# Feed-forward tiles rounded, turned and multiplied in halves, and seven x tiles quantised during cross attention

**Profiler page.** The page is one execution under the profiler, slowest core; times in us unless marked ns, Lnnn a source line. Parts: engine busy times, 40 slices in busy tenths (PEclk is TensorE's granted clock), DMA queues, the critical chain, the costliest instruction groups (busy, mean ns, idle before and its releaser), DMA issues.

```text
span 1435.1 us, 25469 instructions
## 1 busy us (share of the span) xinstructions
PE 1378.6 (96%) x8610; PEld 1090.8 (76%) x8610; DVE 1197.7 (83%) x1986; ACT 819.3 (57%) x1829; POOL 649.7 (45%) x740
## 2 busy tenths in 40 slices
PE   8999999999999999999999999979999999888895
PEld 6888888888888888888888888767777777432332
DVE  6888888888888888888888888756778889889996
ACT  6454545545545454556565556546555555687996
POOL 6634334335245334443433524252244443676663
PEclk9999999999999999999999999999999999998898
DMA  7301101101011010021012111220000003223443
GB/s 279 119 16 45 60 1 44 57 17 44 29 45 44 30 44 16 16 74 60 16 66 74 51 44 52 89 103 31 16 16 17 11 4 119 78 44 74 103 92 89
DMA packets 73285, 79.95 MB, mean 56 GB/s; under 512 B 45910, under 2 KB 46422, under 8 KB 72796
## 3 DMA queue, kind: packets, MB, share of 16 engines
q1 hardware_dynamic: 73180, 78.73, 17.8%
HBM read 59.83 MB, written 8.40 MB: 48 GB/s over the span
## 4 chain that ended last, share of the span: by engine, by line
PE 79%; DVE 11%; issue 6%; POOL 2%; ACT 1%; DMA 0%; DVEq 0%; POOLq 0%; ACTq 0%
PE psum L344 16%; PE psum L346 16%; PE psum L345 16%; PE psum L994 4%; PE psum L409 4%; PE psum L995 4%; PE psum L996 4%; PE psum L388 4%; PE psum L397 3%; PE psum L1073 2%; DVE hn L1786 2%; DVE fsmall L1792 2%; PE psum L411 2%; PE psum L386 2%; PE psum L1085 1%
## 5 line engine op out<-in xcount | busy, mean ns | idle before, releaser
L776 POOL TENSOR_TENSOR qk<-rope_a,rope_b 128x512 f32<-128x512 f32 x128 | 177.1, 1383 | 507.6 <-DVE rope_b L543 507.6
L344 PE MATMUL psum<-x_hi,w_hi 128*128 128x512 f32 x512 | 209.5, 409 | 0.9 <-DVE x_lo L484 0.9
L346 PE MATMUL psum<-x_hi,w_lo 128*128 128x512 f32 x512 | 201.0, 393 | 0.0
L345 PE MATMUL psum<-x_lo,w_hi 128*128 128x512 f32 x512 | 200.2, 391 | 0.0
L543 DVE SCALAR_TENSOR_TENSOR rope_b<-psum,qk_bias,sin 64x512 f32<-64x512 f32 x256 | 191.9, 750 | 3.8
L642 ACT ACTIVATE e<-s 128x384 f32<-128x384 f32 x128 | 66.4, 519 | 214.9 <-DVE s L524 214.9
L344 PE MATMUL psum<-w_hi,x_hi 128*128 128x256 f32 x512 | 147.5, 288 | 1.2 <-DVE v L566 1.2
L346 PE MATMUL psum<-w_hi,x_lo 128*128 128x256 f32 x512 | 144.8, 283 | 0.0
L345 PE MATMUL psum<-w_lo,x_hi 128*128 128x256 f32 x512 | 144.7, 283 | 0.0
L586 DVE TENSOR_TENSOR acc<-psum,acc 128x512 f32<-128x512 f32 x128 | 88.5, 692 | 65.8 <-PE psum L346 49.7
L656 ACT ACTIVATE e<-p 128x128 f32<-128x128 f32 x128 | 39.3, 307 | 174.9 <-DVE p L552 174.9
(11 more groups left out here) (190 smaller groups left out, 3779.6 us busy)
## 6 DMA issues: line engine op xcount, KB each, us to landing
stage<-w_self_dram SPq DMA_DIRECT2D x64, 256.0 KB, 2.9
w_raw<-w_ffn_dram SPq DMA_DIRECT2D x32, 512.0 KB, 3.6
acc<-x_dram SPq DMA_DIRECT2D x4, 1024.0 KB, 6.6
w_signs<-w_sign SPq DMA_DIRECT2D x16, 256.0 KB, 2.1
c_raw<-ctxT_dram SPq DMA_DIRECT2D x8, 512.0 KB, 3.5
xw_raw<-w_cross_dram SPq DMA_DIRECT2D x4, 1024.0 KB, 10.4
w<-w_signs SPq DMA_DIRECT2D x2, 2048.0 KB, 11.6
out_dram<-yb SPq DMA_DIRECT2D x16, 256.0 KB, 2.1
```

The lines of the kernel that those rows point to most:

```text
L344: pe.matmul(ps, ah, bh, start=n == 0, stop=False)
L345: pe.matmul(ps, ah, bl, start=False, stop=False)
L346: last = pe.matmul(ps, al, bh, start=False, stop=n == len(pairs) - 1)
L776: nc.gpsimd.tensor_tensor(qk[:, k % 2, which, :], rope_a[:, which, :], rope_b[:, which, :], ALU.add).then_inc(qk_ready, 1)
```

**Timings so far.**

| what | value |
|---|---|
| median of 3 runs | 1438.99 us (1436.25 to 1439.24) |
| the profiled execution | 1437.03 us |
| its span | 1435.1 us |
| PE, DVE, ACT, POOL busy in the span | 96%, 83%, 57%, 45% |
| DVE busy, 1346 to 1412 us of the span | 64.27 of 66 us |
| DVE busy, 1412 to 1435 us | 9.33 of 23 us |
| PE busy, 1412 to 1435 us, granted clock | 11.22 of 23 us, 0.87 |
| granted clock, 1256 to 1271 us | 0.79 |

**Computes.**

```python
x = _layernorm(x + self_attention(x))
x = _layernorm(x + cross_attention(x, ctx_2048))
x = _layernorm(x + ffn(x))

def activation_quant(x):
    scale = 127.0 / clip(max(abs(x), axis=-1, keepdims=True), EPS, None)
    return clip(round(x * scale), -128.0, 127.0) / scale

def bitlinear(x, w, b):
    return einsum('bsd,fd->bsf', activation_quant(x), weight_quant(w)) + b

def ffn(x):                                   # F = 2048
    h = gelu(bitlinear(x, w1, b1))
    h = layernorm(h, gamma, beta)
    return bitlinear(h, w2, b2)
```

**Modification.** Seven tiles of x (0 to 6) are quantised by GpSimd in the last two batches of cross attention, by the table QUANTISED, into a buffer of their own when turned (xT_ahead); none is left for the first four steps of the feed-forward loop. Tile 14 is rounded and cut by ScalarE in two halves of 1024 columns. Of tile 15 ScalarE does the first half and VectorE the second (last_half). Both tiles are turned by two transfers each and TensorE waits for each half by itself. The last tile is normalised by VectorE (norm_last) with a subtraction and a multiplication, in place of a small GpSimd operation and ScalarE's norm_y. The semaphore x1_kept is gone, and the three loads of rows count on one semaphore.

```diff
+        kept_xT = sb("kept_xT", [P, 7, CH, P], BF16)
...
+        QUANTISED = {(LAST - 1, 2): (0,), (LAST - 1, 3): (1,), (LAST, 0): (2,), (LAST, 1): (3,), (LAST, 2): (4, 5),
+                     (LAST, 3): (6,)}
...
-                nc.scalar.copy(acc[:, tile_at(b, j), :], x1[:, j, :]).then_inc(x1_kept, 1)
+                nc.scalar.copy(acc[:, tile_at(b, j), :], x1[:, j, :])
...
-                    if i < 3 and isinstance(b, int) and b == LAST:
-                        ahead["quantise_x"](pool, i)
+                    for t in QUANTISED.get((b, i), ()) if isinstance(b, int) else ():
+                        ahead["quantise_x"](pool, t)
...
+    AHEAD = 7
+    TAIL = 8152
...
+        kept_tail = sb("kept_tail", [P, TAIL])
+        xT_ahead = sb("xT_ahead", [P, AHEAD, CH, P], BF16)
...
+        HALF = FCH // 2
+        HALVED = TILES - 2
...
+        def turned_x(t):
+            return xT_ahead[:, t, :, :] if t < AHEAD else xT[:, t % 3, :, :]
...
+            turn_x(sp, 0)
             sp.wait_ge(sems["kq_mm"], B * 8)
             for dst, src in ((gamma, "gamma1"), (beta, "beta1"), (b2, "b2")):
-                sp.dma_start(dst[:], T[src].partition_broadcast(P)).then_inc(small_in[src], 16)
+                sp.dma_start(dst[:], T[src].partition_broadcast(P)).then_inc(small_in, 16)
...
+        def turn_x(sp, t):
+            sp.wait_ge(s["xq_ready"], t + 1)
+            if t > AHEAD + 2:
+                sp.wait_ge(s["f1"], (t - 2) * 4)
+            sp.dma_start(turned_x(t), xq[:, t % 2, :], transpose=True).then_inc(xT_in[t % 3], 16)
...
             def turn_h(t):
-                sp.wait_ge(s["hq_ready"], t + 1)
+                if t == HALVED:
+                    sp.wait_ge(s["first_half"], 2)
+                else:
+                    sp.wait_ge(s["hq_ready"], t + 1)
                 if t > 1:
                     sp.wait_ge(s["f2"], t - 1)
                 if t == 0:
                     sp.wait_ge(env["shared_sems"]["xo_mm"], TILES)
-                sp.dma_start(hT[:, t % 2, :, :], hq[:, t % 2, :], transpose=True).then_inc(hT_in[t % 2], 16)
+                if t < HALVED:
+                    sp.dma_start(hT[:, t % 2, :, :], hq[:, t % 2, :], transpose=True).then_inc(hT_in[t % 2], 16)
+                    return
+                sp.dma_start(hT[:, t % 2, 0:HALF, :], hq[:, t % 2, 0:F // 2], transpose=True
+                             ).then_inc(hT_in[t % 2], 16)
+                if t == HALVED:
+                    sp.wait_ge(s["hq_ready"], t + 1)
+                else:
+                    sp.wait_ge(last_step, 5)
+                sp.dma_start(hT[:, t % 2, HALF:FCH, :], hq[:, t % 2, F // 2:F], transpose=True
+                             ).then_inc(half_in[t - HALVED], 16)
...
-            turn_x(0)
-            turn_x(1)
+            for t in range(1, AHEAD):
+                turn_x(sp, t)
             for t in range(TILES + 5):
-                if live(t + 2):
-                    turn_x(t + 2)
+                if t + 2 >= AHEAD and live(t + 2):
+                    turn_x(sp, t + 2)
...
                 for k in range(FCH):
+                    if t >= HALVED and k == HALF:
+                        pe.wait_ge(half_in[t - HALVED], 16)
                     last = pe.matmul(psO[t % 2], hT[:, t % 2, k, :], w2[:, k, :], start=k == 0, stop=k == FCH - 1)
...
+            def last_half():
+                t = TILES - 1
+                part = hn[:, t % 3, F // 2:F]
+                dve.wait_ge(s["h_scaled"], t + 1)
+                nc.vector.tensor_scalar(part, part, hs[:, t % 2:t % 2 + 1], ROUND, ALU.mult, ALU.add
+                                        ).then_inc(last_step, 1)
+                dve.wait_ge(last_step, 4)
+                dve.wait_ge(hT_in[t % 2], t // 2 * 16)
+                nc.vector.tensor_scalar(hq[:, t % 2, F // 2:F], part, -ROUND, None, ALU.add
+                                        ).then_inc(last_step, 1)
+
+            def norm_last():
+                t = TILES - 1
+                p = t % 2
+                dve.wait_ge(s["y_rooted"], t + 1)
+                dve.wait_ge(s["y_normed"], t)
+                nc.vector.tensor_scalar(yb[:, p, :], yb[:, p, :], ymv[:, p, 0:1], yr[:, p:p + 1],
+                                        ALU.subtract, ALU.mult).then_inc(s["y_normed"], 1)
...
+                if t == TILES - 1:
+                    last_half()
+            norm_last()
...
             def round_h(t):
                 p = t % 2
                 act.wait_ge(s["h_scaled"], t + 1)
-                nc.scalar.activation(hn[:, t % 3, :], hn[:, t % 3, :], ACT.Identity, scale=hs[:, p:p + 1], bias=rnd[:]
+                part = hn[:, t % 3, 0:F // 2 if t == TILES - 1 else F]
+                nc.scalar.activation(part, part, ACT.Identity, scale=hs[:, p:p + 1], bias=rnd[:]
                                      ).then_inc(s["rounded"], 1)
 
             def cut_h(t):
                 act.wait_ge(s["rounded"], t + 1)
                 if t > 1:
                     act.wait_ge(hT_in[t % 2], t // 2 * 16)
-                nc.scalar.activation(hq[:, t % 2, :], hn[:, t % 3, :], ACT.Identity, bias=nrnd[:]
+                n = F // 2 if t == TILES - 1 else F
+                nc.scalar.activation(hq[:, t % 2, 0:n], hn[:, t % 3, 0:n], ACT.Identity, bias=nrnd[:]
...
+            def halve_h(t):
+                p = t % 2
+                act.wait_ge(s["h_scaled"], t + 1)
+                act.wait_ge(hT_in[p], t // 2 * 16)
+                for n in range(2):
+                    cols = slice(n * F // 2, (n + 1) * F // 2)
+                    part = hn[:, t % 3, cols]
+                    rounded, cut, done = ((s["first_half"], s["first_half"], 1), (s["rounded"], s["hq_ready"], t + 1))[n]
+                    nc.scalar.activation(part, part, ACT.Identity, scale=hs[:, p:p + 1], bias=rnd[:]
+                                         ).then_inc(rounded, 1)
+                    act.wait_ge(rounded, done)
+                    nc.scalar.activation(hq[:, p, cols], part, ACT.Identity, bias=nrnd[:]).then_inc(cut, 1)
...
-                if live(t - 4):
+                if live(t - 4) and t - 4 < TILES - 1:
                     norm_y(t - 4)
...
+                if t - 1 == HALVED:
+                    halve_h(t - 1)
+                elif live(t - 1):
                     round_h(t - 1)
                     cut_h(t - 1)
...
+                if t == TILES - 1:
+                    return
...
-                if live(t + 3):
+                if t + 3 >= AHEAD and live(t + 3):
                     round_x(pool, t + 3)
                     cut_x(pool, t + 3)
```

More of the change, by code:

```diff
@@ L929, in cross_attention @@
         x1_ready = sem("x1_ready")
-        x1_kept = sem("x1_kept")
         mask_ready = sem("mask_ready")
@@ L940, in cross_attention @@
         x2_shifted = sem("x2_shifted")
-        env["shared_sems"].update(kq_mm=kq_mm, kq_out=kq_out, x1_kept=x1_kept, c_ready=c_ready, xw_ready=w_ready,
+        env["shared_sems"].update(kq_mm=kq_mm, kq_out=kq_out, last_step=last_step, c_ready=c_ready, xw_ready=w_ready,
                                   wo_ready=wo_ready, xo_mm=o_mm, xv_mm=v_mm, clipped=clipped, y_out=y_out)
@@ L1236, in finish_last @@
                 nc.vector.tensor_tensor(tile, tile, gamma[:], ALU.mult).then_inc(last_step, 1)
-                dve.wait_ge(x1_kept, TILES)
                 dve.wait_ge(last_step, 1)
@@ L1364, in x1_norm @@
                 act.wait_ge(x1_shifted, b * 3 + 3)
-                wait(act, x1_kept, b * 2)
                 for j in range(2):
@@ L1496, in finish_y @@
                     nc.gpsimd.tensor_tensor(tile, tile, beta[:], ALU.add).then_inc(betaed, 1)
-                    pool.wait_ge(x1_kept, b * 2 + j + 1)
                     pool.wait_ge(betaed, b * 2 + j + 1)
@@ L1588, in feed_forward @@
                  "rounded hq_ready f2 acc_biased y_ready y_stat y_aggr y_guarded y_rooted y_centred "
-                 "y_normed").split()
+                 "y_normed first_half").split()
         s = {n: sem("f_" + n) for n in names}
         w_in = [sem(f"w{n + 1}_in") for n in range(2)]
-        small_in = {n: sem(n + "_in") for n in ("gamma1", "beta1", "b2")}
+        small_in = sem("rows3_in")
+        last_step = env["shared_sems"]["last_step"]
+        half_in = [sem(f"hT_half_in{n}") for n in range(2)]
         out_done2 = [out_done, sem("out_done1")]
@@ L1610, in load_weights @@
                              w_signs[n * half:(n + 1) * half].rearrange("n p k -> p n k")).then_inc(w_in[n], 16)
+            turn_x(sp, 0)
             sp.wait_ge(sems["kq_mm"], B * 8)
             for dst, src in ((gamma, "gamma1"), (beta, "beta1"), (b2, "b2")):
-                sp.dma_start(dst[:], T[src].partition_broadcast(P)).then_inc(small_in[src], 16)
-        def sync(sp):
[L1616 to L1620, removed]
+                sp.dma_start(dst[:], T[src].partition_broadcast(P)).then_inc(small_in, 16)
[4 more added lines that the diff above has]
```

(19 more changed lines are left out.)

**Predicted.** VectorE was taken to set the feed-forward's pace (64.27 of 66 us busy), with a serial chain alone behind its last scale. Tail 1.8 + norm 0.5 + collisions 1.2 = 3.5 us, rounded up a little: 1435.2 us, range 1431.5 to 1438.5.

**Outcome.** About level: a run takes 0.38% less time than it did.

| kernel | median of its runs | lowest to highest | ratio to the kernel before, 95% interval |
|---|---|---|---|
| before, 5 runs | 1437.73 us | 1436.25 to 1439.24 | |
| the change, 5 runs | 1431.94 us | 1431.84 to 1434.73 | 0.9962 (0.9947 to 0.9977) |
| the change again, another job, 5 runs | 1432.40 us | 1431.79 to 1433.44 | 0.9961 (0.9947 to 0.9975) |

The change makes the kernel faster by 0.38%, which is 5.5 us of 1437.73; the two medians lie 5.8 us apart. With two more runs the median before is 1437.73 us, 1.3 us under the 1438.99 of the first three. The profiled execution is the slowest of the first five (1434.73 us, span 1432.6 us); the other four lie between 1431.84 and 1432.11 us. A second profile of the same code was therefore taken (1433.31 us, span 1431.2 us).

What follows compares the result with a forecast made beforehand.

Steps and rivals of the forecast that it cites:

- The last product starts 3.4 us earlier: Tail: with tile 15's rounding, cutting and turning halved, its second half lands by 1423.3 us and its product starts 3.4 us earlier.
- TensorE goes idle for about 3 us ahead of it and then runs slow, so 1.7 us of this is given back: Tail, after tile 14's product: about 3 us idle, last product 5.3 us; 1.8 us saved, 3.5 if the clock stays.
- The last norm saves 0.5 us: Kernel's end: VectorE's norm replaces 0.27 us of GpSimd, 0.81 us of ScalarE and a hand-over, saving 0.5 us.
- The output projection starts about as before, and VectorE's late first norm is absorbed: Hand-over: projection starts at 1256.8 us about as before; first norm some 2.5 us later, inside 2.91 us of existing idle time.
- Fewer collisions of GpSimd and VectorE, 1.2 us: Behind the first norm: GpSimd freer, collisions stretching VectorE's gamma step from 2.35 to 3.33 and 3.15 us may go: about 1.2 us.

**Why the prediction was right, and where its sum was off.**

The prediction was 1435.2 us with a range of 1431.5 to 1438.5 and faster as the likeliest side; 1431.94 lies in the range, 0.4 us above its lower end. The kernel became 5.5 us faster by the ratio where 3.5 was summed, so the direction and the mechanism held and the size was too small. Of the 3.3 us between 1435.2 and 1431.94, 1.3 have nothing to do with the change: the prediction started from a median of three runs, 1438.99 us, and five give 1437.73.

**Main cause of the measured outcome.** The serial chain behind VectorE's last reciprocal, which ends the scale of the last tile, got shorter: from there to the end of the span it was 18.71 us before and 15.32 us in the second profile of the change, 3.4 us less. 2.8 us of it is the shorter way to the last product (8.76 to 5.97 us, by rounding, cutting and turning the last tile in two halves side by side) and 0.6 us the last norm on VectorE (2.13 to 1.50 us). In the first profile the last product ran at the lower clock, which took 2.9 us of this back (18.24 us). The second cause is GpSimd's x work gone from the feed-forward: counted from a fixed mark, a score product of cross attention near 1212 us, VectorE came to tile 7 of the feed-forward 1.4 us sooner. With this part alone the kernel took 1436.00 us against 1438.08, and with the halves and the last norm alone 1436.34 against 1438.08. From the mark to the end the second profile is 5.4 us shorter than before: 3.4 in the tail, 1.4 up to tile 7, and 0.7 between, which no part of the sum had and which the runs don't tie to the change.

- *The last product starts 3.4 us earlier.* It was 2.8 us. A half turn landed after about 3.2 us, near the interpolated 3.0, and TensorE started 3.35 us after the issue; but ScalarE's two half steps took 1.24 and 1.15 us, more than half of 2.09 and 2.00.
- *TensorE goes idle for about 3 us ahead of it and then runs slow, so 1.7 us of this is given back.* This is the step that was mis-sized: it left 1.8 us saved, and the second profile shows 2.8. The idle time came (2.95 and 2.90 us), and once the product took 6.52 us, at a granted clock of 0.55; behind idle time of almost the same length it took 3.61 us at 1.00 in the second profile. The prediction had reckoned with 5.3, the length that the product of tile 14 had before; of the last products in the traces only the one of the kernel with the halves and the last norm alone came to it (5.30 us at 0.68). Whether the clock falls was taken as settled by the length of the idle time, and the traces do not bear that out. With 11 matmuls put into the idle time, whose result nobody reads, it took 3.62 us in both kernels that had them. On the clock the Trainium skill, page "TensorE: Matmul & The Clock Gate", section "Part 1: The HAM clock gate (the "warmup" mystery)", says that the moment of the change depends on a phase that doesn't start with the kernel, so the same kernel differs from run to run; by that, the two profiles of one code, 6.52 and 3.61 us behind almost equal idle times, agree.
- *The last norm saves 0.5 us.* It saved 0.6.
- *The output projection starts about as before, and VectorE's late first norm is absorbed.* Both held: the last low part of cross attention's output, which the projection waits for, came at 1255.43 us against 1256.07, the norm was 2.7 us late (1255.50 against 1252.83), and VectorE went on at 1271.21 against 1271.45 with 0.90 us of idle time left of the 2.91 that it had at tile 2.
- *Fewer collisions of GpSimd and VectorE, 1.2 us.* From the mark to VectorE's gamma step of tile 7 it was 1.4 us in both profiles of the change. Over all traces, the five with the early quantisation took 117.84 to 118.68 us for this, the three without 119.83 to 120.07, so this gain is clear. Of the two long gamma steps that were named, the one of tile 4 went from 3.15 to 2.35 us, as GpSimd's last sum of cross attention is now over before it starts. That of tile 2 stayed (3.33 before, 3.35 and 3.44 in the change): GpSimd adds beta in cross attention's last norm beside it, and in the change's first profile that began 0.07 us ahead of the step (1271.39 against 1271.46). In the kernel with the early quantisation alone VectorE began 0.12 us ahead instead (1270.82 against 1270.94), and its step was short (2.35) while GpSimd's took 3.37 us in place of 1.27. The lengths fit what the Trainium skill says on the page "SBUF — State Buffer", section "SBUF: two separate sides": a VectorE operation with two inputs in SBUF and a GpSimd operation shut each other out for a whole instruction. Here GpSimd's cut took 2.53 us instead of 0.62 where it met such a step.
- *Not in the sum:* 1.0 us of VectorE idle time at tile 8 was gone in both profiles of the change, worth 0.7 us net up to the last reciprocal. It is not the change's doing as far as the runs show. It was 0.71 and 0.74 us in two other kernels with the early quantisation, and absent in one without it. It goes with how long TensorE's first product of tile 8 runs at the lower clock: some 9 us in the kernel before (1331.7 to 1340.6), some 4 us in the change's first profile (1330.4 to 1334.2). In that too the executions of one kernel can differ.

**What stays open.** The halves and the last norm alone gained 1.8 us by the ratio and the early quantisation alone 2.1, together 3.9, where the whole change gained 5.5. The intervals (0.9978 to 0.9996 and 0.9977 to 0.9995 alone, 0.9947 to 0.9977 together) do not rule out that the parts simply add up; the medians say that together they are worth some 1.6 us more. In the trace with the halves and the last norm alone the last product took 5.30 us at a granted clock of 0.68, and none of its 11 runs is under 1434.90 us, so most of them may have had a slow one too; runs without a profile don't show it. Whether and why the clock stays up there more often when both parts are in was not settled: the kernel meant to tell it, that kernel with matmuls put into the idle time, met a late transfer (1436.25 us, 0.9984 to 1.0002 of the kernel before).

**What to carry to other kernels.**

At the end of a kernel, where one tile's chain runs alone, halve the steps and put the halves on two engines: each half step shortens the path although the total work grows (here by 2.8 us). Halve only the last tile unless a run shows more: with the tile before it whole again the kernel took 1432.44 us, no longer than the change. Price it twice, with the last product at either clock, since the idle time that the shortening opens ahead of TensorE may cost back almost all of it (here the end took 18.71 us before, and 15.32 or 18.24 after). And move an engine's side work to the stage where its neighbour has slack, even where that delays something, if the row behind shows idle time that can take it up.

**What the runs showed that was not expected.**

- The same 16 matmuls took 6.52, 5.30 and 3.61 us behind 2.95, 2.93 and 2.90 us of idle time, at granted clocks of 0.55, 0.68 and 1.00.
- In both kernels with 11 matmuls put ahead of the last product, the second half of tile 14 reached TensorE 4.8 us after its transfer's issue; in the three other profiles that turn it in halves, about 3.2. In both, a transfer of 0.02 MB on an instruction queue fell into that turn (at 1415.0 and 1416.0 us), where it came behind the turns without the added matmuls (1421.7 us in the change's first profile). So adding instructions may move a load of code onto a transfer that the path waits for; that it was the cause is likely and not shown.
- When VectorE's gamma step and GpSimd's addition started within 0.12 us of each other, the one that was second was stretched: VectorE's step took 3.35 us behind GpSimd and 2.35 ahead of it, where GpSimd's 1.27 us became 3.37.
- VectorE rounds and cuts 1024 columns in 0.75 and 0.69 us, ScalarE in 1.24 and 1.15. An even split leaves VectorE done 0.9 us before ScalarE (1416.04 against 1416.98).
